# Adding the high and low halves of gathered rows in the same 256 columns of PSUM, in a graph, attention and expert kernel

## The chip, the cores and the metric

One core of one Trainium2 chip runs the whole program. The metric is the device time of one execution in microseconds; of several runs the median is given.

## What is computed

There are 6250 nodes of 256 features and 100000 edges, sorted by their destination. The rows are layer-normed (xn), then a graph convolution (a mean over each node's incoming edges) and a linear attention are added to x, and then a top-1 mixture of eight experts with a capacity. Cut to what matters here:

```python
xn = _layernorm(x)
Wh = xn @ W + b
summed = segment_sum(Wh[edge_src], edge_dst, 6250)
deg = segment_sum(ones(100000), edge_dst, 6250)
gnn = summed / maximum(deg, 1)[:, None]
x = x + gnn + linear_attention(xn)
x = x + experts(_layernorm(x))        # 8 experts, 256 -> 1024 -> 256, top 1
```

## The kernel before, in words

The nodes are worked in 49 tiles of 128 rows. At the start each layer-normed row is written to a table in DRAM as 512 columns of fp16: the row's high half in columns 0 to 255 and its low half (what the high half left over) in columns 256 to 511, both scaled by LO. A row gathered from the table so holds the value as a sum of two.

**The sums.** POOL (GpSimd) gathers 128 rows at a time by an indirect DMA (`gather`, L625), four to a group, and keeps a ring of seven groups. Before it fills a group it waits for `slots`, which PE raises when it is done with a group; when a group has landed POOL reports it (L602, `relayed`). PE (TensorE) adds a group to a tile's sum in `add` (L974 to 990): it waits for `relayed`, multiplies a 128 x 128 one-hot matrix of destinations by each of the group's four gathered blocks into the PSUM bank pA (L984, weights are the one-hot, 512 columns move), counts the edges in pD by one matmul (L987), and after a tile's last group ends the sum with a small matmul (L990) that raises `agg_done`. There are 244 adds over all tiles; a tile has 29 at first and 3 at the end, since the edges' destinations crowd on low node numbers. `sum_start` (L1011, L1012) zeroes pA and pD by a matmul with zeros before a tile, and `sum_rest` (L1026 to 1044) runs the adds in loops whose bounds are in registers, so that the addresses of one-hots and groups are worked out by PE's sequencer at each matmul.

**What DVE and ACT do with a sum.** DVE (VectorE) builds the one-hots: those of a tile's first four adds ahead of the tile (`early`, L1501), further ones as slots come free (`late`, L1475). After `agg_done` it takes the degrees out of pD (`degrees`, L1577 to 1589) and raises `rdeg_ok`. ACT (ScalarE) then reads the high halves' sum, scales it by rdeg and writes it to `ss` (`ready`, L740); DVE adds the low halves' sum, scaled likewise (`combine`, L1591 to 1595), and raises `s_ok`. PE waits for that in `turn_sums` (L1146), and transposes ss for its next step's projection (`project_sum`, L1107).

**Order of the work.** Each engine runs a list written out by hand, step by step, one tile a step; semaphores tie the lists together. Up to about 250 us the keys of the attention are made and tile 0's adds stand between. In steps 0 to 9 PE also attends to pairs of tiles (L1050 to 1079) and DVE's `combine` stands after `place` (L1653 to 1662) and before `attend`, whose first lines make rden (L1560, L1562). From step 10 on a step holds a job of one expert too (`hidden` L1139, with weights that SP's queue loads at L431, and `expert` L1130), and DVE's order is `late`, `degrees`, `next_tile` (the early one-hots), `combine`, `node_out` (L1621), `place`, `plan`, `residual`, `route`, `post` (up to L1705). After the last tile a loop works the rest of the jobs.

Of the kernel before, what the change touches and what calls it, by code (L numbers as in the profile page):

```python
# [8 lines left out]
ALU = mybir.AluOpType  # L9
ACT = mybir.ActivationFunctionType  # L10
# [3 lines left out]
D = 256  # L14
# [6 lines left out]
NT = -(-N // P)  # L21
# [4 lines left out]
RQ = 7  # L26
# [12 lines left out]
OQ = 4  # L39
# [40 lines left out]
def gps_block(nc, x, src, dst, gnn_w, gnn_b, wq, bq, wk, bk, wv, bv, wo, bo,  # L80
# [8 lines left out]
    with ExitStack() as ctx:  # L89
        def sb(name, shape, dt=F32):  # L90
            return ctx.enter_context(nc.sbuf_tensor(name, shape, dt))

        def bank(name):
            return ctx.enter_context(nc.psum_tensor(name, [P, 512], F32))

        def sem(name):
            return ctx.enter_context(nc.semaphore(name))
# [31 lines left out]
        groups = gathered.rearrange("p (r g) d -> p r g d", g=G)  # L129
# [3 lines left out]
        def part_of(n):  # L133
            at[0] += n
            assert at[0] <= x0 + NT * DX, at[0] - x0 - NT * DX
            return shared[:, at[0] - n:at[0]]
# [13 lines left out]
        ss = part_of(D)  # L150
# [31 lines left out]
        zero16, ones16, tri16 = c16[:, 0, :], c16[:, 1, :], c16[:, 2, :]  # L182
        any16 = c16[:, :, :].rearrange("p a b -> p (a b)")
# [20 lines left out]
        onehot = sb("onehot", [P, OQ, G, P], F16)  # L204
# [10 lines left out]
        rdeg = sb("rdeg", [P, 1])  # L215
# [18 lines left out]
        pA = bank("pA")  # L234
# [8 lines left out]
        names = """w_in w_late w_more w_big consts iota_ok ident_ok e_src e_dst e_padded e_f32 e_ps e_copied e_bound e_bt e_lohi  # L243
          e_rowps e_row e_newps e_new e_baseps spans_ok idx_ok x_pad zeroed tab_st rows_z ln_stats ln_std ln_rs ln_nm ln_xn ln_xv
          xt_ps xt_sb ln_hi ln_lo gw_wide gw_sb gc_in gc_ps gc_ok k_ps kb_ok ke_ok kk_ok kv_used gs_ok gt_ps gt_ok
          kvt_ps kvt_ok m_ps ms_ok bg_in slots relayed oh_slots oh_ready oh_late agg_done rdeg_ok ah_ok s_ok xe_in xo_in tb_ok
          q_ps den_ps at_ps at_ok qe_ok qf_ok rd_ok dn_ok rx_ps qn_ok px_ps px_free t_ps t_sb x1_ok st_ok sd_ok nmx_ok ex_ok oh_ok row_ok row_st
          row_stored row_free scat_done plan_ok tail_ok w1a_in w1b_in b2_in b2_ok j_in xj_ok h0_ps h1_ps h_sb y_ps y_sb
          fin_ok fin_sc fin_free dve_c agg_c share_c x1_c tb_c route_c place_c plan_c post_c nodes_ok sp_hold act_hold dve_hold
# [1 line left out]
        S = {n: sem(n) for n in names}  # L251
# [21 lines left out]
        def hold(eng, name):  # L273

            eng.sem_inc(S[name], 1)

        def batch_tiles(i):
            return range(i * NB, min(i * NB + NB, NT))
# [382 lines left out]
        def _(a):  # L661
# [74 lines left out]
            def ready(t):  # L736

                a.wait_ge(S["rdeg_ok"], t + 1)
                a.sem_inc(S["act_hold"], 1)
                a.activation(ss, pA[:, 0:D], ACT.Copy, scale=rdeg[:, 0:1]).then_inc(S["ah_ok"], 1)  # L740

            def count_on(t):

# [115 lines left out]
            n = a.value_load(tail_n, min_val=LEAD, max_val=NX * JOBS)  # L859
# [12 lines left out]
        def _(pe):  # L872
# [19 lines left out]
            for t in range(NT):  # L892
# [13 lines left out]
                if GC_T <= t < GC_T + 5 * DK:  # L906
# [4 lines left out]
                    for i in range(DK):  # L911
                        if w < 2:
                            ins = pe.matmul(pH0[:, (w * DK + k) * NX:(w * DK + k + 1) * NX], turned_w[:, w, i, k * P:(k + 1) * P], gws[:, i, :],
                                            start=(i == 0), stop=(i == DK - 1))
                    if w >= 2:
                        ins = pe.matmul(pH0[:, (2 + w) * NX:(3 + w) * NX], wide_b[:, w - 2, k, :], gws[:, k, :],
                                        start=(k == 0), stop=(k == DK - 1))
# [49 lines left out]
            with pe.register("held") as at_r, pe.register("pair") as pair_r, pe.register("now") as now_r, pe.register("lo") as lo_r, pe.register("mid") as mid_r, pe.register("last") as last_r:  # L967
# [7 lines left out]
                def add(f, final, late=False):  # L975
                    n = pe.snap(f - pe.snap(lo_r))
                    pe.wait_ge(S["relayed"], f + 1)
                    pe.sem_inc(S["pe_hold"], 1)
                    if late:
                        pe.reg_add(pair_r, pair_r, 1)  # L980
                        pe.wait_ge(S["oh_late"], pe.snap(pair_r))
                    for j in range(G):
                        stop = final and j == G - 1
                        m = pe.matmul(pA[:, :], onehot[:, n % OQ, j, :], groups[:, f % RQ, j, :], start=False, stop=stop)  # L984
                        if j == G - 1 and not final:
                            m.then_inc(S["slots"], 1)
                    m = pe.matmul(pD[:, :], ones16, onehot[:, n % OQ, :, :].rearrange("p g n -> p (g n)"), start=False, stop=False)  # L987
                    m.then_inc(S["oh_slots"], 1)
                    if final:
                        pe.matmul(pD[:, 0:1], zero16, any16[:, 0:1], start=False, stop=True).then_inc(S["agg_done"], 1)  # L990
# [6 lines left out]
                def sum_start(w):  # L997

                    lo = pe.snap(w // PACK)
                    pe.reg_mov(now_r, lo)  # L1000
                    pe.reg_mov(lo_r, lo)
                    pe.reg_alu(mid_r, lo_r, EARLY, ALU.add)
                    pe.reg_mov(last_r, lo + w % PACK - 1)
                    at_ = pe.snap(at_r)
                    with pe.If(at_ < lo):
                        with pe.Fori(at_, lo) as f:
                            pe.wait_ge(S["relayed"], f + 1)
                            pe.sem_inc(S["slots"], 1)
                        pe.sem_inc(S["pe_hold"], 1)

                    pe.matmul(pA[:, :], zero16, any16, start=True, stop=False)  # L1011
                    pe.matmul(pD[:, :], zero16, any16, start=True, stop=False)  # L1012
                def sum_some():

# [209 lines left out]
                for k in range(DK):  # L1224
# [3 lines left out]
                    for i in range(DK):  # L1228
                        ins = pe.matmul(pT[:, k * P:(k + 1) * P], wvs[:, i, k * P:(k + 1) * P], gt[:, i, k * P:(k + 1) * P],
                                        start=False, stop=(i == DK - 1))  # L1230
# [26 lines left out]
                n = pe.value_load(tail_n, min_val=LEAD, max_val=NX * JOBS)  # L1257
                with pe.Fori(0, n - 1) as i:
                    j = i + J0
# [14 lines left out]
        def _(v):  # L1274
# [76 lines left out]
            for i in range(BATCHES):  # L1351
                t0, n = i * NB, len(batch_tiles(i))
# [113 lines left out]
            with v.register("pair_v") as pair_r, v.register("first") as first_r, v.register("early_end") as mid_r, v.register("end") as end_r, v.register("first_n") as first_n, v.register("early_n") as mid_n, v.register("size") as size_r, v.register("size_n") as size_n, v.register("used") as used_r, v.register("need") as need_r:  # L1466
# [19 lines left out]
                def load_ends(t):  # L1486

                    v.load((first_n, mid_n, size_n), ends[0:1, :, bass.ds(t, 1)])  # L1488
# [99 lines left out]
                    assert k.n == K["agg_c"]  # L1588
                    v.reciprocal(rdeg[:, :], deg[:, :]).then_inc(S["rdeg_ok"], 1)  # L1589

                def combine(t):  # L1591

                    v.wait_ge(S["ah_ok"], t + 1)
                    hold(v, "dve_hold")
                    v.scalar_tensor_tensor(ss, pA[:, D:2 * D], rdeg[:, 0:1], ss, ALU.mult, ALU.add).then_inc(S["s_ok"], 1)

                def residual(t):

                    k = part("tb_c", t)
                    v.wait_ge(S["rdeg_ok"], t + 1)  # L1600
                    hold(v, "dve_hold")
                    v.wait_ge(S["at_ok"], t + 2)
                    hold(v, "dve_hold")
                    k.mark(v.scalar_tensor_tensor(tg[:, :], gcon[:, 2, :], mask[:, 0:1], xgs[:, t, :], ALU.mult, ALU.add))
                    assert k.n == K["tb_c"]
                    v.scalar_tensor_tensor(tb, bgb, mask[:, 0:1], attended(t), ALU.mult, ALU.add).then_inc(S["tb_ok"], 1)
# [100 lines left out]
                def step(t, planned=True, job=True, pairs=None, three=True):  # L1707

                    inner = not isinstance(t, int)
                    if inner or t < NT:  # L1710
                        late(t)
                        degrees(t, inner or t + 1 < NT)
                    if pairs:
                        if inner or t >= 2:
                            place(t - 2)
                        combine(t)
                        lo, hi = pairs
                        last_pairs = not inner and t == T0 - 1
                        attend(lo, 0)
                        early_part(t + 1, 0)  # L1720
                        attend(lo, 1)
                        early_part(t + 1, 1)
                        if last_pairs:
                            early_part(t + 1, 2)
                            early_part(t + 1, 3)
                            attend((NT - 1) // 2, 0)
                            keep(NT - 1, (NT - 1) // 2 * 16 + 16, 0)
                        else:
                            attend(lo + 1, 0)
                            early_part(t + 1, 2)  # L1730
                            attend(lo + 1, 1)
                            early_part(t + 1, 3)
                            if three:
                                attend(lo + 2, 0)
                                attend(lo + 2, 1)
                        load_ends(t + 2)
                    elif inner or t + 1 < NT:
                        next_tile(t)
                    if not pairs and (inner or t < NT):
                        combine(t)  # L1740
                    if inner or 1 <= t <= NT:
                        node_out(t - 1)
                    if not pairs:
                        place(t - 2)
                    if planned:
                        plan(t - T0 + LEAD, 1.0 if isinstance(t, int) and t == END - 1 else float(P))
                    if inner or t >= 1:
                        v.sem_inc(S["px_free"], 1)
                    if inner or t < NT:
                        residual(t)  # L1750
                    if inner or 1 <= t <= NT:
                        route(t - 1)
                    if job:
                        post(t - T0 - 1)
# [77 lines left out]
                n = v.value_load(tail_n, min_val=LEAD, max_val=NX * JOBS)  # L1832
# [34 lines left out]
```

## Time and profile before

| what | us |
|---|---|
| runs | 1465.05, 1457.47, 1464.01 |
| median | 1464.01 |
| profiled execution | 1455.72 |
| its span in the trace | 1454.0 |
| PE busy in it | 1131.4 (78%) |
| POOL busy | 949.1 (65%) |
| DVE busy | 861.9 (59%) |
| ACT busy | 558.2 (38%) |

The mean granted clock of TensorE over the span is 0.925 of full speed. Busy times are sums over stages with different limits, and none of the engines is busy throughout; so the tables of stages and of waits are what to read. The clock of a row is read from how long the same matmul takes: 1.03 us for an add's four matmuls at 2.4 GHz.

### The profile page before, as it was taken

How to read it: one execution, taken by the hardware profiler on the slowest of the kernel's cores; microseconds unless marked ns; L12 is line 12 of the kernel's file. 1: busy time of each engine (PE TensorE's matmuls, PEld its weight loads, DVE VectorE, ACT ScalarE, POOL GpSimd, SP SyncE). 2: the span in 40 equal slices, each digit the busy share in tenths (PEclk: the TensorE clock that was granted, in tenths of full speed). 3: DMA queues.
4: the chain of work that ended last, by engine and by line, in shares of the span. 5: the costliest groups of instructions: out<-in, count | busy, mean ns of one | idle time of the engine just before them, and what ended most of it. 6: DMA issues, size and time to landing. Idle time of an engine off the chain costs nothing.

```text
span 1454.0 us, 33328 instructions
## 1 busy us (share of the span) xinstructions
PE 1131.4 (78%) x5962; PEld 784.3 (54%) x5963; DVE 861.9 (59%) x3202; ACT 558.2 (38%) x1460; POOL 949.1 (65%) x969
## 2 busy tenths in 40 slices
PE   3679776777788778778587787888787888886995
PEld 2467554443444444355355554665565665565885
DVE  6754332434445555666465666677777777776454
ACT  4832211122233334343242443454454445444342
POOL 5547776777776776677677677776767757614611
PEclk9599997979999999899888999999999999998898
DMA  7593333444454455455545555555555645635662
GB/s 246 180 287 95 103 103 106 116 145 118 142 152 140 143 157 175 135 168 157 160 148 160 167 167 160 158 157 188 170 164 166 205 157 170 198 93 172 197 193 81
DMA packets 141728, 228.89 MB, mean 157 GB/s; under 512 B 29855, under 2 KB 86723, under 8 KB 141618
## 3 DMA queue, kind: packets, MB, share of 16 engines
q0 software_dynamic: 42800, 115.65, 26.4%
q1 hardware_dynamic: 97454, 111.65, 24.8%
q14 instruction: 91, 0.75, 0.2%
q10 hardware_dynamic: 1364, 0.54, 0.2%
q8 instruction: 19, 0.31, 0.1%
HBM read 194.65 MB, written 34.81 MB: 158 GB/s over the span
## 4 chain that ended last, share of the span: by engine, by line
issue 26%; PE 24%; POOL 22%; DVE 12%; DMA 5%; DVEq 3%; ACT 2%; POOLq 2%; SPq 1%; ACTq 0%; PEldq 0%
POOL shared L625 21%; PE pA L984 5%; PE pH L1139 4%; PE pY L1130 4%; PE pQ L1050 2%; DMA shared<-in_L_ffn_b_dram 2%; DMA shared<-in_x_dram 1%; PE pY L1079 1%; PE pY L1077 1%; DMA shared<-in_L_ffn_w_dram 1%; PE pD L987 1%; DVEq L1488 1%; PE pX L1107 1%; PE pH L1060 1%; PE pH L961 1%
## 5 line engine op out<-in xcount | busy, mean ns | idle before, releaser
L625 POOL DMA_INDIRECT shared<-table,idx x784 | 800.6, 1021 | 313.1 <-issue 259.7
L984 PE MATMUL pA<-shared,onehot 128*128 x976 | 273.7, 406 | 187.6 <-POOLq L602 94.4
L984 PEld LDWEIGHTS pA<-shared,onehot 128*128 x976 | 97.1, 99 | 356.5 <-issue 309.2
L1130 PE MATMUL pY<-w2s,shared 128*128 x832 | 203.6, 400 | 19.2 <-issue 14.0
L1139 PE MATMUL pH<-shared 128*128 128x128 f32 x1664 | 195.2, 275 | 8.7 <-DMA shared<-in_L_ffn_w_dram 8.7
L1139 PEld LDWEIGHTS pH<-shared 128*128 128x128 f32 x1664 | 193.7, 192 | 13.1 <-DMA shared<-in_L_ffn_w_dram 10.7
L1130 PEld LDWEIGHTS pY<-w2s,shared 128*128 128x128 f32 x832 | 161.6, 200 | 45.6 <-issue 24.0
L740 ACT ACTIVATE shared<-pA,rdeg 128x256 f32<-128x256 f32 x49 | 23.3, 475 | 338.8 <-DVE rdeg L1589 338.8
L812 ACT ACTIVATE shared<-pH,b1s 128x128 f32<-128x128 f32 x416 | 117.0, 373 | 90.8 <-PE pH L1139 81.5
L1577 DVE CUSTOM_DVE_ANT_1 pD<-pD,ident 128x512 f32<-128x512 f32 x49 | 34.3, 700 | 148.4 <-PE pD L990 138.6
L576 POOL DMA_INDIRECT rows<-rows_sb,row_at x49 | 52.0, 1061 | 82.8 <-issue 81.2
L987 PE MATMUL pD<-onehot,c 128*128 x244 | 98.7, 404 | 0.0
L550 POOL DMA_INDIRECT out_dram<-xts,jtok x52 | 52.0, 1000 | 69.3 <-issue 69.3
L1501 DVE TENSOR_TENSOR onehot<-node_ids,dst_t 128x2048 f16 (+1 forms) x39 | 89.6, 2297 | 8.4 <-issue 8.4
L750 ACT ACTIVATE shared<-pQ,bqs 128x128 f32<-128x128 f32 x196 | 60.4, 359 | 75.4 <-PE pQ L1050 69.8
L1475 DVE TENSOR_TENSOR onehot<-node_ids,dst_t 128x512 f32 (+1 forms) x65 | 45.1, 694 | 55.2 <-PE pD L987 44.5
L1107 PE MATMUL pX<-wgs,shared 128*128 128x264 f32 x196 | 66.6, 470 | 8.7 <-issue 6.4
L1050 PE MATMUL pQ<-xts,wqs 128*128 (+1 forms) x392 | 60.1, 300 | 10.9 <-ACT shared L750 10.7
L777 ACT ACT_TABLE_LOAD x49 | 62.9, 1283 | 0.9
L784 ACT ACT_TABLE_LOAD x49 | 62.9, 1283 | 0.3
L1050 PEld LDWEIGHTS pQ<-xts,wqs 128*128 128x128 f32 x392 | 51.9, 206 | 20.2 <-issue 19.8
L715 ACT ACTIVATE w2s<-w2s 128x256 f32<-128x256 f32 x49 | 20.4, 416 | 107.2 <-DVE w2s L1454 105.8
(278 smaller groups left out, 1784.8 us busy)
## 6 DMA issues: line engine op xcount, KB each, us to landing
shared<-in_L_ffn_w_dram SPq DMA_DIRECT2D x104, 512.0 KB
shared<-table,idx POOLq DMA_INDIRECT x784
w2s<-in_L_ffn_w_dram SPq DMA_DIRECT2D x8, 1024.0 KB
rows<-rows_sb SPq DMA_DIRECT2D x7, 1040.0 KB, 14.8
shared<-rows SPq DMA_DIRECT2D x52, 130.0 KB
shared<-in_L_ffn_b_dram SPq DMA_DIRECT2D x52, 128.0 KB
shared<-in_x_dram SPq DMA_DIRECT2D x12, 512.0 KB, 8.8
table<-w2s SPq DMA_DIRECT2D x12, 512.0 KB, 3.7
```

The costliest lines, as they stand in the source:

```text
L625: g.indirect_dma_start(gathered[:, s * G + j, :], None, table[:, :], bass.IndirectOffsetOnAxis(ap=idx[:, q * G + j:q * G + j + 1], axis=0) ...
L750: ins = a.activation(out_[:, k * P:(k + 1) * P], pQ[:, k * P:(k + 1) * P], f, bias=bqs[:, k:k + 1])
L777: a.activation(sd[:, 0:1], sc[:, 1:2], ACT.Sqrt, bias=eps[:, 0:1]).then_inc(S["sd_ok"], 1)
L784: a.activation(lg[:, 1, :], lg[:, 0, :], ACT.Exp, bias=sc[:, 4:5], accum_out=sc[:, 5:6]).then_inc(S["ex_ok"], 1)
L812: ins = a.activation(hs[:, h * FC // 2 + c, :], ph[:, c * P:(c + 1) * P], ACT.Relu, bias=b1s[:, bass.ds(e * FC + h * FC // 2 + c, 1)])
L984: m = pe.matmul(pA[:, :], onehot[:, n % OQ, j, :], groups[:, f % RQ, j, :], start=False, stop=stop)
L987: m = pe.matmul(pD[:, :], ones16, onehot[:, n % OQ, :, :].rearrange("p g n -> p (g n)"), start=False, stop=False)
L1050: ins = pe.matmul(pQ[:, m * P:(m + 1) * P], wqs[:, k, m * P:(m + 1) * P], xts[:, bass.ds(t, 1), k, :].rearrange("p t n -> p (t n)"), start ...
L1107: ins = pe.matmul(pX[:, 0:GW], st[:, m * P:(m + 1) * P], wgs[:, m, :], start=(m == 0), stop=(m == DK - 1))
L1130: ins = pe.matmul(pY[:, 0:D], hs[:, c, :], w2s[:, bass.ds(e * FC * D + c * D, D)], start=(c == 0), stop=(c == FC - 1))
L1139: ins = pe.matmul((pH0, pH1)[h][:, c * P:(c + 1) * P], w1b[:, h, k, c * P:(c + 1) * P], xjt[:, k * P:(k + 1) * P], start=(k == 0), stop=(k ...
L1501: v.tensor_tensor(onehot[:, :, :, :].rearrange("p q g n -> p (q g) n"), nodes_of(t).rearrange("p (a n) -> p a n", a=1).broadcast_to([P, EA ...
```

## The change

pA uses columns 0 to 255 alone. Each gathered block is multiplied in two matmuls with the same one-hot, first its high half's columns and then its low half's, both added up in the same 256 columns. The zeroing matmul of pA covers 256 columns. ACT's scaled copy (L740) so has the whole sum, and raises `s_ok` itself; `combine` and the semaphore `ah_ok` are gone.

```diff
@@ ready, on ACT
-                a.activation(ss, pA[:, 0:D], ACT.Copy, scale=rdeg[:, 0:1]).then_inc(S["ah_ok"], 1)
+                a.activation(ss, pA[:, 0:D], ACT.Copy, scale=rdeg[:, 0:1]).then_inc(S["s_ok"], 1)
@@ add, on PE
                     for j in range(G):
                         stop = final and j == G - 1
-                        m = pe.matmul(pA[:, :], onehot[:, n % OQ, j, :], groups[:, f % RQ, j, :], start=False, stop=stop)
+                        for h in range(2):
+                            m = pe.matmul(pA[:, 0:D], onehot[:, n % OQ, j, :], groups[:, f % RQ, j, h * D:(h + 1) * D],
+                                          start=False, stop=stop and h == 1)
@@ sum_start, on PE
-                    pe.matmul(pA[:, :], zero16, any16, start=True, stop=False)
+                    pe.matmul(pA[:, 0:D], zero16, any16[:, 0:D], start=True, stop=False)
                     pe.matmul(pD[:, :], zero16, any16, start=True, stop=False)
@@ on DVE
-                def combine(t):
-
-                    v.wait_ge(S["ah_ok"], t + 1)
-                    hold(v, "dve_hold")
-                    v.scalar_tensor_tensor(ss, pA[:, D:2 * D], rdeg[:, 0:1], ss, ALU.mult, ALU.add).then_inc(S["s_ok"], 1)
-
@@ step, on DVE
                         if inner or t >= 2:
                             place(t - 2)
-                        combine(t)
                         lo, hi = pairs
...
                         next_tile(t)
-                    if not pairs and (inner or t < NT):
-                        combine(t)
                     if inner or 1 <= t <= NT:
                         node_out(t - 1)
```

On PE, the last of a group's four blocks in an add; an ISA row computes addresses, onehot is the matmul's weights, and shared stands for the gathered group. Before:

```order
L984 ISA
L984 MATMUL pA<-shared,onehot 128x512
L987 REGISTER_ALU
L987 MATMUL pD<-onehot,c 128x512
L1030 REGISTER_ALU
```

And with the change:

```order
L985 ISA
L985 MATMUL pA<-shared,onehot 128x256
L985 ISA
L985 MATMUL pA<-shared,onehot 128x256
L989 REGISTER_ALU
L989 MATMUL pD<-onehot,c 128x512
L1032 REGISTER_ALU
```

The block's one matmul of 512 columns has become two of 256, the second with an address row of its own; since each of the four blocks is so, the way to the count matmul (L989 now) is four pairs longer.

On DVE, from the degrees to the node's row, in a step that holds an expert's job. Before:

```order
L1589 RECIPROCAL rdeg<-deg 128x1 [waits agg_c]
L1500 ISA
L1501 TENSOR_TENSOR onehot<-node_ids,dst_t 128x2048
L1488 TENSOR_LOAD ends
L1595 SCALAR_TENSOR_TENSOR shared<-pA,rdeg,shared 128x256 [waits ah_ok]
L1621 TENSOR_TENSOR rows_sb<-pX,shared 128x256 [waits tb_ok,tb_c,row_stored,row_free,px_ps]
```

And with the change:

```order
L1591 RECIPROCAL rdeg<-deg 128x1 [waits agg_c]
L1502 ISA
L1503 TENSOR_TENSOR onehot<-node_ids,dst_t 128x2048
L1490 TENSOR_LOAD ends
L1617 TENSOR_TENSOR rows_sb<-pX,shared 128x256 [waits tb_ok,tb_c,row_stored,row_free,px_ps]
```

The addition between the load of the ends and the node's row is gone, with its wait for ACT; nothing takes its place.

## Rows read from the trace of the kernel before

**Rows 1.** The page's chain that ended last: share of the span by engine.

```profile
issue 26%; PE 24%; POOL 22%; DVE 12%; DMA 5%; DVEq 3%; ACT 2%; POOLq 2%; SPq 1%; ACTq 0%; PEldq 0%
```

**Rows 2.** PE's timeline, 1247.5 to 1256: start, us, line, operation, count [idle before, releaser].

```profile
1249.12 1.03 PE L984 MATMUL pA<-shared,onehot 128*128 x4 [0.72 <-POOLq L602]
1249.99 0.38 PE L987 MATMUL pD<-onehot,c 128*128 x1
1250.77 1.03 PE L984 MATMUL pA<-shared,onehot 128*128 x4 [0.41 <-issue]
...
1253.85 0.17 PE L990 MATMUL pD<-c 128*128 128x1 f16 x1
```

**Rows 3.** Timeline of PE's weight loads, 717 to 719.5.

```profile
717.24 0.55 PEld L984 LDWEIGHTS pA<-shared,onehot 128*128 x4 [0.90 <-issue]
```

**Rows 4.** Line 984, 1250.3 to 1251.5: durations in ns (least, median, most).

```profile
L984 PEldq FUSED_REGOPS  x5: 51/74/230, 1250.4 to 1251.1; - x5
L984 PEld LDWEIGHTS pA<-shared,onehot x4: 95/95/96, 1250.8 to 1251.2; 128*128 x4
```

**Rows 5.** Timeline, 700 to 732: an add's matmuls at the low clock level.

```profile
727.98 1.89 PE L984 MATMUL pA<-shared,onehot 128*128 x4 [3.18 <-POOLq L602]
```

**Rows 6.** Line 984 by stage: PE busy (matmuls), PEld, granted clock, DMA share, GB/s.

```profile
111.00:250.00 139.00, 31.64 (x116) 11.39 (x116) 0.94 0.36 103
250.00:640.00 390.00, 94.52 (x320) 32.93 (x320) 0.92 0.49 144
640.00:912.00 272.00, 64.97 (x224) 22.43 (x224) 0.89 0.51 159
912.00:1119.00 207.00, 44.30 (x168) 16.18 (x168) 0.98 0.54 169
1119.00:1302.00 183.00, 38.28 (x148) 14.14 (x148) 1.00 0.54 168
```

**Rows 7.** Waits, 111 to 250: us in total, times, longest us.

```profile
PE pA L984 <- POOLq L602: 23.4, 10, 5.8
```

**Rows 8.** Waits, 250 to 640.

```profile
POOL shared L625 <- PE pA L984: 19.2, 17, 3.7
PE pA L984 <- POOLq L602: 18.5, 12, 3.8
...
PE pA L984 <- DVE onehot L1475: 10.1, 9, 1.6
```

**Rows 9.** Waits, 640 to 912.

```profile
PE pA L984 <- POOLq L602: 47.8, 15, 6.7
```

**Rows 10.** Waits, 912 to 1119.

```profile
PE pH L1139 <- DMA shared<-in_L_ffn_w_dram: 7.2, 3, 3.4
...
PE pA L984 <- POOLq L602: 3.3, 3, 2.1
```

**Rows 11.** Waits, 1119 to 1302.

```profile
PE pH L1139 <- DMA shared<-in_L_ffn_w_dram: 3.7, 2, 2.8
```

**Rows 12.** Line 1595, the addition on DVE: durations in ns (least, median, most).

```profile
L1595 DVE SCALAR_TENSOR_TENSOR shared<-pA,rdeg,shared x49: 471/478/485, 248.3 to 1307.5; 128x256 f32<-128x256 f32 x49
```

**Rows 13.** DVE's timeline in the pair stage, 477 to 479.

```profile
477.76 0.48 DVE L1595 SCALAR_TENSOR_TENSOR shared<-pA,rdeg,shared 128x256 f32<-128x256 f32 x1 [0.28 <-DVE row_at L1662]
478.16 0.16 DVE L1560 TENSOR_SCALAR rden<-pH 128x8 f32<-128x8 f32 x1
```

**Rows 14.** PE's timeline, 1140 to 1238.5: the last matmuls of three tiles' sums.

```profile
1143.55 0.17 PE L990 MATMUL pD<-c 128*128 128x1 f16 x1
...
1158.69 0.17 PE L990 MATMUL pD<-c 128*128 128x1 f16 x1
...
1237.87 0.17 PE L990 MATMUL pD<-c 128*128 128x1 f16 x1
```

**Rows 15.** DVE's timeline, 1241 to 1243: the degrees of the tile ended at 1237.87.

```profile
1241.82 0.70 DVE L1577 CUSTOM_DVE_ANT_1 pD<-pD,ident 128x512 f32<-128x512 f32 x1 [0.54 <-issue]
```

**Rows 16.** The chain of waits, 1225 to 1246: start, us, what.

```profile
1229.42 0.48 DVE shared L1595
```

More of the change, by code:

```diff
@@ L245, in gps_block @@
           xt_ps xt_sb ln_hi ln_lo gw_wide gw_sb gc_in gc_ps gc_ok k_ps kb_ok ke_ok kk_ok kv_used gs_ok gt_ps gt_ok
-          kvt_ps kvt_ok m_ps ms_ok bg_in slots relayed oh_slots oh_ready oh_late agg_done rdeg_ok ah_ok s_ok xe_in xo_in tb_ok
+          kvt_ps kvt_ok m_ps ms_ok bg_in slots relayed oh_slots oh_ready oh_late agg_done rdeg_ok s_ok xe_in xo_in tb_ok
           q_ps den_ps at_ps at_ok qe_ok qf_ok rd_ok dn_ok rx_ps qn_ok px_ps px_free t_ps t_sb x1_ok st_ok sd_ok nmx_ok ex_ok oh_ok row_ok row_st
```

## Prediction

> **What bounds the kernel now.** I read the chain of waits first, since it names the engines on the way to the end: PE's work is 24% of it, "issue" (an engine busy with its own instruction stream) 26%, POOL 22%, DVE 12% [rows 1]. No engine bounds the whole program, so the change must be priced stage by stage. Next comes PE's timeline through one tile's adds, because the change doubles the matmuls there. An add is four matmuls of 512 columns (L984) and one count matmul (L987). The count starts 0.87 us after the first matmul, so the array takes 0.217 us for each, 1.08 us for five; yet the next add starts 1.65 us after the first (1250.77 against 1249.12), and 0.41 us of idle "issue" stands before it [rows 2]. The array is done and waits: PE's instruction stream paces an add. The weight loads show the pace inside: four take 0.55 us from the first's start to the last's end [rows 3], and one lasts 95 ns [rows 4], so they start (0.55 - 0.095)/3 = 0.151 us apart. Between two of them the sequencer computes addresses, 74 ns at the median, 51 at the least [rows 4]. At the low clock level (1.2 GHz) four matmuls last 1.89 us instead of 1.03 [rows 5]; there the array paces.
>
> Last, the adds and the waits by stage say where a slower add is felt. 29 adds stand in 111 to 250 us, 80 to 640, 56 to 912, 42 to 1119 and 37 to 1302 (matmuls divided by four) [rows 6], 244 in all; none stand in the tail. PE waits for POOL's gathers 23.4 us in the first of these stages [rows 7], 18.5 in the second [rows 8], 47.8 in the third [rows 9], 3.3 in the fourth [rows 10]. So POOL leads in the first and the third. In the second POOL itself stands 19.2 us, 17 times, until PE frees a slot [rows 8]: there PE leads. In the last two neither waits much for the other.
>
> **The change, part by part.** *Each add has four more pairs of weight load and matmul.* The array sees the same columns: 8 x 256 = 4 x 512. The sequencer sees four more pairs, each with an address instruction of its own. A pair now costs 151 ns, of which 74 are its address instruction and 77 the rest. In a new pair the one-hot's address is already known and only the second half of the group is addressed, so I give it the shortest address instruction of the view, 51 ns: 77 + 51 = 128 ns, **4 x 0.128 = 0.51 us an add**, 1.65 to 2.16 us. The bounds: nothing, if the array paces after all (its 1.08 us stay), and 4 x 0.151 = 0.60 if the new pairs are like the old. I take 0.51, nearer the upper one, because the 0.41 us of idle array [rows 2] shows that the sequencer is already the later of the two.
>
> Here a rule speaks for the other end. The Trainium skill, "TensorE: Matmul & The Clock Gate", section "Wait — 56ns, not 53.3ns?", has back-to-back warm matmuls start columns / 2.4 GHz plus about 2.5 ns apart. By it a pair of 256 columns costs 2.5 ns more than one of 512: an estimate of 0.01 us an add and 2.4 us in all, where my price comes to 125. The 0.217 us of five consecutive matmuls agrees with it; the 1.65 us between adds does not, since it holds 0.57 us in which no column starts (1.65 - 1.08; the row's 0.41 counts from the last matmul's end instead).
>
> *By stage.* 111 to 250: 29 x 0.51 = 15 us, under the 23.4 that PE waits for POOL: nothing. 250 to 640: 80 x 0.51 = 40.8. The waits for POOL stand with the first long tiles and take up at most what the adds before them lose; I take 12 of their 18.5. Nine waits for DVE's one-hots (10.1 us [rows 8]) end just after the add before them, so a later PE takes some of them up; I take 3.5. Less about 5 for the addition that falls away (below), PE is about 20 us late at 640. What counts there is POOL's lateness, as POOL leads next. Its gathers wait for PE's slots already, so most passes on; between nothing and 20 I take **16**, leaving 4 for the lead that the ring of seven groups gives. 640 to 912: 56 x 0.51 = 28.6, under 47.8 of waits for POOL: **nothing**, and the 16 stay. 912 to 1119: 42 x 0.51 = 21.4, less 7.2 of waits for expert weights [rows 10] and 3.3 for POOL, both of which a later PE finds ended: **+11**. 1119 to 1302: 37 x 0.51 = 18.9, less 3.7 of weight waits [rows 11] and less what DVE now holds PE up: 15.2, less 6.6, **+8.6**. The 6.6 come from the tiles' ends: 15.14 us from one to the next at 1143.55, 15.98 from 1237.87 to 1253.85 [rows 2, 14], three adds each. The later tile is DVE's step, not PE's: DVE begins a tile's degrees at 1241.82 [rows 15], 3.8 us after PE's last matmul there ended, at 1237.87 + 0.17. With 1.53 us more PE needs about 16.6, which again makes PE the later; the 0.9 to 1.1 us that it waits today, in six or seven tiles, is taken up.
>
> *The addition on DVE falls away.* 49 times 478 ns [rows 12], 23.4 us of DVE. It counts only where DVE is on the path. In the pair stage it runs at 477.76, after row_at and before rden's addition, for which PE's next matmuls wait [rows 13]: about 0.5 us a tile in ten tiles, the 5 above. In the last stage the chain runs through it [rows 16], and it would be worth 0.48 a tile, were PE not the later by then. Elsewhere DVE waits for PE and it is worth nothing. The sum is then ready when ScalarE's one pass ends, ahead of DVE's one-hots rather than behind them; who waits for it is PE's transposes, and only in the last tiles.
>
> *The rest.* Zeroing pA takes half the columns: between nothing and 49 x 0.11 = 5 us by the array's pace; I take nothing, as the add behind it stands 0.72 us longer for POOL [rows 2]. ScalarE's instruction is the same. No wait is added. After the last add DVE's lag is gone: -1 us.
>
> Sum: 16 + 11 + 8.6 - 1 = **+34.6**, on the profiled execution's 1455.7 us. The runs' median, 1464.0, is 8.3 above that execution; I add the same: **1464.0 + 34.6 = 1499 us**.
>
> **The rivals.**
> (a) *The array paces, or the sequencer's extra work hides.* Then an add costs the same and only the gains stay: 5 in the pair stage, 0.48 a tile in the last ten or so, perhaps 1 at the end: 8 to 11 less, **1454**. It decides if four more pairs fit in the 0.57 us without columns per add, that is if that idle time is a fixed delay after the array's end. For it: the five matmuls of an add follow each other without a gap. Against it: the "issue" before the next add. The skill's rule above gives this case, with 2.4 us back.
> (b) *POOL's ring takes up the second stage.* PE's 20 us there don't reach the gathers; only the late stages cost: 11 + 8.6 - 1 = 19, **1483**. For it: 47.8 us of waits behind it. Against it: 19.2 us in which POOL already waits for slots.
> (c) *Both small.* A price of about 0.15 us an add, as where the low clock makes the array pace, against the gains of (a): **within 7 us of 1464**.
> (d) *Less is taken up.* If the waits move instead of shrinking, because gathers and weights start later too, all 215 adds after 250 us cost: 215 x 0.51 = 110, less 5: **1569**; halfway to that from my sum is 1534.
> That the change isn't in the program is no rival: the order of PE's instructions shows the eight pairs, and DVE's the gap.
>
> **How the numbers follow.** My forecast has 0.60: the idle time before each add is the plainest row here. (a) 0.12, (b) 0.14, (c) 0.08, (d) 0.06. The forecast's own range, with 0 to 20 us passed to POOL and 0.60 us an add (48 - 20.5 = 27.5, 14.7, 11.9, -1: 53), is 1483 to 1517. The range I give, 1460 to 1540, takes in (b), (c) but for its edge, and the lower half of (d); it leaves out (a). A measurement tells 0.5%, 7.3 us, from no change: 1456.7 to 1471.3. Faster is (a), 0.12; same is (c), 0.08; slower the rest, 0.80.
>
> **What would show it.** The line of the adds then has 1952 matmuls, weight loads as many, an add starts about 2.16 us after the one before it instead of 1.65, and at the high clock the idle "issue" before it grows. PE's waits for POOL from 640 to 912 should shrink by half or more, POOL's waits for PE's slots from 250 to 640 should grow well over 19 us, DVE should again wait for PE at each tile's end from 1220 on, and a tile of three adds there take about 16.6 us. If adds still follow each other in 1.65 us, the price is wrong and (a) holds. If they take 2.16 and the time is not up, the waits took up more than I let them.

## The result, and the profile after

The changed kernel takes **1498.35 us**, the median of ten runs (1495.38 to 1513.20), against 1461.24 before, also of ten: 1.027 times as long, with a 95% interval of 1.024 to 1.0299, or 37.1 us. The three runs that stood ahead of the prediction had put the kernel before at 1464.0. The profiled execution took 1500.02 us, its span 1498.3. The two spans lie 44.3 us apart, more than the medians, because the profiled execution before was 5.5 us under its median and the one after 1.7 over: 44.3 - 5.5 - 1.7 = 37.1.

The chain that ended last, from the page of the changed kernel, by engine; [rows 1] had PE at 24%, POOL at 22% and DVE at 12%:

```profile
PE 40%; issue 23%; POOL 18%; DMA 7%; DVE 5%; POOLq 2%; ACT 2%; SPq 1%; DVEq 1%; ACTq 0%
```

PE has gained 16 points; DVE has lost 7, POOL 4 and "issue" 3. PE's timeline through the three adds and the end of one tile's sum, and the end of the next, answers to [rows 2, 14]:

```profile
1280.92 1.26 PE L985 MATMUL pA<-shared,onehot 128*128 x8 [0.41 <-issue]
...
1283.05 1.28 PE L985 MATMUL pA<-shared,onehot 128*128 x8 [0.65 <-issue]
1284.16 0.38 PE L989 MATMUL pD<-onehot,c 128*128 x1
1285.58 1.30 PE L985 MATMUL pA<-shared,onehot 128*128 x8 [1.04 <-issue]
1286.71 0.38 PE L989 MATMUL pD<-onehot,c 128*128 x1
1286.92 0.17 PE L992 MATMUL pD<-c 128*128 128x1 f16 x1
...
1303.45 0.17 PE L992 MATMUL pD<-c 128*128 128x1 f16 x1
```

The adds start 2.13 and 2.53 us apart, where they started 1.65 and 1.99 us apart before ([rows 2]; the third of that tile starts at 1252.76). The eight matmuls now take 1.11 us from the first's start to the count's where four took 0.87, though the columns are the same: they start about 0.14 us apart, and 256 columns need 0.108 (half of the 0.217 in a row of 512). PE's weight loads show where the rest of the 0.48 us is. The count's load, before and with the change:

```profile
1249.78 0.10 PEld L987 LDWEIGHTS pD<-onehot,c 128*128 128x128 f16 x1
...
1281.99 0.10 PEld L989 LDWEIGHTS pD<-onehot,c 128*128 128x128 f16 x1
```

It stood 0.67 us behind the add's first load (1249.11), ahead of the array, and stands 1.08 us behind it now (1280.91). So 0.41 of the 0.48 us lie between those two loads, where the new pairs are. A tile of three adds takes 16.53 us from end to end (1303.45 - 1286.92) where it took 15.14 with PE ahead and 15.98 with DVE behind. The address instructions of one such add (least, median, most, in ns) are nine, at least five of them no longer than 46 ns; [rows 4] had five with a median of 74:

```profile
L985 PEldq FUSED_REGOPS  x9: 46/46/224, 1285.2 to 1286.5; - x9
```

And DVE in the last stage stands ready when PE ends a tile, instead of 3.8 us late as in [rows 15]; its wait before the degrees has the releaser PE:

```profile
1287.31 0.70 DVE L1579 CUSTOM_DVE_ANT_1 pD<-pD,ident 128x512 f32<-128x512 f32 x1 [1.61 <-PE pD L992]
```

The waits by stage (in total, times, longest), over the same tiles as in [rows 7 to 11], which now end at 253, 666, 937, 1159 and 1353 us. First stage, second (three rows), third, fourth, and two of the fifth:

```profile
PE pA L985 <- POOLq L602: 18.0, 6, 5.6
...
POOL shared L625 <- PE pA L985: 39.2, 13, 10.6
PE pA L985 <- POOLq L602: 20.5, 16, 3.9
...
PE pA L985 <- DVE onehot L1477: 4.1, 3, 1.4
...
PE pA L985 <- POOLq L602: 19.0, 9, 4.2
...
PE pA L985 <- POOLq L602: 3.1, 5, 0.7
...
DVE pD L1579 <- PE pD L992: 20.0, 11, 3.5
...
PE pA L985 <- POOLq L602: 1.3, 2, 0.7
```

In the second stage POOL waits 39.2 us for PE's slots, twice what it did; in the third PE's waits for POOL fall from 47.8 to 19.0; the waits for expert weights (7.2 and 3.7 us before) are gone from the fourth and fifth. So in the third stage, and with the weights, the slower adds ate the waits; in the second, fourth and fifth PE's waits for POOL stayed about as they were, and in the second the slower adds pushed POOL back.

Where the time went is read off the ends of tiles 10, 24 and 48. Before, from PE's timeline:

```profile
622.84 0.17 PE L990 MATMUL pD<-c 128*128 128x1 f16 x1
...
911.81 0.21 PE L990 MATMUL pD<-c 128*128 128x1 f16 x1
...
1302.01 0.17 PE L990 MATMUL pD<-c 128*128 128x1 f16 x1
```

And of the changed kernel:

```profile
648.22 0.17 PE L992 MATMUL pD<-c 128*128 128x1 f16 x1
...
936.79 0.21 PE L992 MATMUL pD<-c 128*128 128x1 f16 x1
...
1353.04 0.17 PE L992 MATMUL pD<-c 128*128 128x1 f16 x1
```

The lateness is 25.4 us at tile 10, 25.0 at tile 24 and 51.0 at tile 48, and 44.3 at the end: plus 25 in the pair stage, nothing while POOL leads, plus 26 in the last two stages, and 6.7 given back in the tail. (Traces of the same instructions differ too: up to tile 24 PE's instructions in split_end, below, are those of before, and its tile 24 ends 9.5 us later. The 25 us stand in the traces of three kernels, the changed one, split_keep and split_early.)

### The profile page after: what moved, and what is told of

It is laid out like the page before. It is cut to its first block, busy times and chain, and to the rows that moved or that the text cites. A ratio compares the mean times of both kernels' runs of the same rounds, so it can differ in the third digit from the quotient of the medians.

```text
span 1498.3 us, 36158 instructions
## 1 busy us (share of the span) xinstructions
PE 1183.7 (79%) x6938; PEld 879.6 (59%) x6939; DVE 828.2 (55%) x3153; ACT 557.3 (37%) x1460; POOL 954.6 (64%) x969
## 4 chain that ended last, share of the span: by engine, by line
PE 40%; issue 23%; POOL 18%; DMA 7%; DVE 5%; POOLq 2%; ACT 2%; SPq 1%; DVEq 1%; ACTq 0%
POOL shared L625 17%; PE pA L985 11%; PE pY L1132 8%; PE pH L1141 7%; DMA shared<-table,idx 4%; PE pX L1109 2%; PE pQ L1052 2%; PE pD L989 2%; DMA shared<-in_x_dram 1%; PE pH L961 1%; PE pY L1081 1%; PE pY L1079 1%; DMA shared<-in_L_ffn_b_dram 1%; PE pH L1062 1%; DVE w2s L1326 1%
## 5 line engine op out<-in xcount | busy, mean ns | idle before, releaser
L985 PE MATMUL pA<-shared,onehot 128*128 x1952 | 330.8, 300 | 191.2 <-issue 124.9
L985 PEld LDWEIGHTS pA<-shared,onehot 128*128 x1952 | 196.1, 100 | 354.4 <-issue 274.1
L740 ACT ACTIVATE shared<-pA,rdeg 128x256 f32<-128x256 f32 x49 | 23.2, 474 | 408.1 <-DVE rdeg L1591 408.1
L576 POOL DMA_INDIRECT rows<-rows_sb,row_at x49 | 56.7, 1156 | 98.0 <-issue 98.0
L989 PE MATMUL pD<-onehot,c 128*128 x244 | 100.7, 413 | 0.0
L1109 PE MATMUL pX<-wgs,shared 128*128 128x264 f32 x196 | 70.5, 494 | 15.8 <-issue 13.9
L1109 PEld LDWEIGHTS pX<-wgs,shared 128*128 128x128 f32 x196 | 42.7, 241 | 34.2 <-issue 28.4
```

The lines of the kernel that those rows point to most:

```text
L985: m = pe.matmul(pA[:, 0:D], onehot[:, n % OQ, j, :], groups[:, f % RQ, j, h * D:(h + 1) * D], start=False, stop=stop and h == 1)
L1109: ins = pe.matmul(pX[:, 0:GW], st[:, m * P:(m + 1) * P], wgs[:, m, :], start=(m == 0), stop=(m == DK - 1))
```

## The experiments

My theory: PE's sequencer, not its array, paces an add; the four added pairs cost 0.51 us, and what of it shows is settled stage by stage. Against it: that the array paces (a), that POOL's ring takes the early part up (b), that every add costs wherever it stands (d). Rival (c), a price of about 0.15 us an add, falls with the 0.48 and 0.54 us of the rows above. Distances are to the runs of the kernel before that were made beside each kernel, whose medians go from 1457.75 to 1461.24.

**split_keep** makes the eight matmuls, but into separate halves of pA, and keeps DVE's addition:

```diff
-                        m = pe.matmul(pA[:, :], onehot[:, n % OQ, j, :], groups[:, f % RQ, j, :], start=False, stop=stop)
+                        for h in range(2):
+                            m = pe.matmul(pA[:, h * D:(h + 1) * D], onehot[:, n % OQ, j, :], groups[:, f % RQ, j, h * D:(h + 1) * D],
+                                          start=False, stop=stop and h == 1)
```

> Eight matmuls of 256 columns an add as in the change, but into separate halves of pA, with DVE's addition kept: the price of the four more pairs alone. If PE's sequencer paces an add, it starts about 2.17 us after the one before instead of 1.65, and the program takes about 5 us more than the changed kernel, which has the addition's gain in the pair stage: about 1503. If the array paces, an add takes 1.65 as before and the program 1461.

Measured: 1499.87 us, 1.029 of before (1.0262 to 1.0317). Its tiles 10, 24 and 48 end at 648.97, 935.40 and 1351.57, as those of the changed kernel. The whole loss comes from the pairs, and not from adding both halves into the same columns. The addition on DVE, kept here, makes no difference that can be told: 41.5 us above its before against 37.1, with intervals that overlap and don't rule out the 5 I gave it. The trace does speak against those 5: they were to come from the pair stage, and tile 10 ends within 0.8 us of the changed kernel's. DVE, with its addition, starts on the degrees 0.2 us after PE at every tile's end.

**no_comb** leaves DVE's addition (the low halves' sum) out of the kernel before and lets ACT raise s_ok; the matmuls stay.

```diff
-                a.activation(ss, pA[:, 0:D], ACT.Copy, scale=rdeg[:, 0:1]).then_inc(S["ah_ok"], 1)
+                a.activation(ss, pA[:, 0:D], ACT.Copy, scale=rdeg[:, 0:1]).then_inc(S["s_ok"], 1)
...
-                        combine(t)
```

> Four matmuls of 512 columns as before, but DVE's addition is left out (the low halves' sum is not used): the addition's gain alone. By my theory it counts in the pair stage (about 5 us, of which some is lost in the waits for POOL) and from 1220 us on, where DVE holds PE up (3 us, and 2 to 3 in the tail): 8 to 11 us less, about 1452. If the addition lies beside other work everywhere: 1461.

Measured: 1443.72, 0.9915 (0.9885 to 0.9945), 14.6 us less by the medians and 8 to 17 by the interval, which reaches the 8 to 11 that I gave it. None of it comes from the pair stage: its tile 10 ends 1 us before that of the kernel before and its tile 24 1 us after. By tile 48 it is 6.4 us ahead, and at the end 14.3; of the 7.9 us between, 6.9 lie behind the last degrees, where the trace of before is the longest of all (below). In the last tiles PE's ends of tiles are 15.0 us apart, where [rows 2, 14] have 15.98:

```profile
1280.63 0.17 PE L990 MATMUL pD<-c 128*128 128x1 f16 x1
...
1295.63 0.17 PE L990 MATMUL pD<-c 128*128 128x1 f16 x1
```

So up to tile 48 the addition is worth something only where DVE is the later engine, and in the changed kernel it no longer is.

**hi_only** is no_comb with half the columns in each of the four matmuls (and in the zeroing of pA, as in the changed kernel):

```diff
-                        m = pe.matmul(pA[:, :], onehot[:, n % OQ, j, :], groups[:, f % RQ, j, :], start=False, stop=stop)
+                        m = pe.matmul(pA[:, 0:D], onehot[:, n % OQ, j, :], groups[:, f % RQ, j, 0:D], start=False, stop=stop)
```

> As no_comb (DVE's addition and the low halves left out), and each of the four matmuls moves 256 columns instead of 512: the same instructions, half the columns. If the sequencer paces an add, the time is that of no_comb within 3 us. If the array paces, each add is 4 x 0.108 = 0.43 us shorter, which over the stages where PE leads gives 20 to 35 us less than no_comb.

Measured: 1454.57, 0.9983 (0.9958 to 1.0008): 11 us *more* than no_comb. Half the columns give nothing, which speaks against rival (a); but neither theory had the loss. PE's timeline, late in the program:

```profile
1101.19 0.78 PE L984 MATMUL pA<-shared,onehot 128*128 x4 [0.38 <-issue]
1101.81 0.38 PE L987 MATMUL pD<-onehot,c 128*128 x1
1102.85 0.74 PE L984 MATMUL pA<-shared,onehot 128*128 x4 [0.66 <-issue]
```

The adds start 1.66 us apart with half the columns, as with all of them, and the count lasts 0.38 us, as at the high level in [rows 2]: the columns don't pace, and (a) falls. What is worse is the clock. Line 984 of hi_only in the second to fifth stage (the granted clock of the whole stretch is the third figure from the end):

```profile
253.00:640.00 387.00, 73.13 (x304) 30.97 (x304) 0.78 0.46 140
640.00:912.00 272.00, 47.58 (x232) 22.59 (x232) 0.86 0.50 157
912.00:1119.00 207.00, 32.69 (x168) 16.15 (x168) 0.90 0.54 172
1119.00:1302.00 183.00, 28.09 (x144) 13.84 (x144) 0.94 0.54 172
```

And of no_comb:

```profile
253.00:640.00 387.00, 93.11 (x320) 32.54 (x320) 0.94 0.48 145
640.00:912.00 272.00, 66.38 (x223) 22.74 (x224) 0.89 0.50 158
912.00:1119.00 207.00, 44.10 (x170) 16.07 (x168) 0.99 0.54 172
1119.00:1302.00 183.00, 38.28 (x148) 14.15 (x148) 1.00 0.53 167
```

Over the whole span the granted clock was 0.86 to 0.87 in all ten runs of hi_only and 0.92 to 0.93 in those of no_comb. That it causes the 11 us was not tested.

**static4** puts four more pairs, whose addresses are fixed (zeros times a constant of 256 columns), into each add of the kernel before:

```diff
-                        m = pe.matmul(pA[:, :], onehot[:, n % OQ, j, :], groups[:, f % RQ, j, :], start=False, stop=stop)
+                        m = pe.matmul(pA[:, :], onehot[:, n % OQ, j, :], groups[:, f % RQ, j, :], start=False, stop=stop and False)
+                        m = pe.matmul(pA[:, 0:D], zero16, any16[:, 0:D], start=False, stop=stop)
```

> The kernel before with four more pairs in each add that need no address instruction: zeros times a constant of 256 columns, added to pA, so that the values stay. By my split of a pair (77 ns besides its address instruction) an add becomes 4 x 0.077 = 0.31 us longer, 1.96, and the program about 1484. If only address instructions cost time: 1461. If a pair costs 128 ns whatever its addresses: about 1503, as split_keep.

Measured: 1466.17, 1.0057 (1.0032 to 1.0081), a third of what I gave it. PE's timeline through a tile's three adds:

```profile
1098.35 0.39 PE L984 MATMUL pA<-shared,onehot 128*128 x1 [0.28 <-issue]
1098.57 0.27 PE L985 MATMUL pA<-c 128*128 128x256 f16 x1
1098.68 0.38 PE L984 MATMUL pA<-shared,onehot 128*128 x1
...
1099.66 0.38 PE L988 MATMUL pD<-onehot,c 128*128 x1
1100.02 0.39 PE L984 MATMUL pA<-shared,onehot 128*128 x1
...
1102.02 0.39 PE L984 MATMUL pA<-shared,onehot 128*128 x1 [0.31 <-issue]
```

The adds start 1.67 and 2.00 us apart, in the kernel before 1.65 and 1.99 (1252.76 follows 1250.77 there): four pairs more cost the sequencer nothing. The array runs 1.31 us without a gap where it ran 0.87. So my split of a pair is wrong. It is not 77 ns of pair and 51 or 74 of address instruction; the whole 0.13 to 0.15 us stands or falls with the address instruction. Where the program's 7.8 us arise was not tested; its trace is 7.3 us late at tile 10.

**split_early, split_mid and split_end** are split_keep in tiles 0 to 10, 11 to 24 and 25 to 48 alone: `add` is told by its step whether to make one matmul or two, and PE's loop over the steps is parted in two at step 24.

```diff
-                        m = pe.matmul(pA[:, :], onehot[:, n % OQ, j, :], groups[:, f % RQ, j, :], start=False, stop=stop)
+                        for h in range(2 if two else 1):
+                            c = slice(h * D, (h + 1) * D) if two else slice(0, 2 * D)
+                            m = pe.matmul(pA[:, c], onehot[:, n % OQ, j, :], groups[:, f % RQ, j, c], start=False, stop=stop and c.stop == 2 * D)
```

> The kernel before with eight matmuls of 256 columns an add (into separate halves of pA, DVE's addition kept) in tiles 0 to 10 alone, 104 of the 244 adds; the others as before. My theory: PE's lateness in the pair stage goes on to POOL and stays, as it did in the changed kernel's trace (25 us late at tile 10, 25 at tile 24): about 1483. If POOL's ring takes it up and the waits for POOL from 640 to 912 swallow it (rival b): at most 5 us more than before, 1463.

Measured: 1482.74, 1.0155 (1.0113 to 1.0197), 23.4 us more. Its tiles 10 and 24 end at 648.43 and 938.51, 25.6 and 26.7 us late: the lateness goes to POOL whole, through the third stage and to the end (25.7 us between the spans). POOL's waits for PE in the second stage:

```profile
POOL shared L625 <- PE pA L986: 43.9, 15, 10.6
```

Rival (b) falls.

> The same in tiles 11 to 24 alone, 61 adds, where PE waits for POOL 47.8 us. My theory: 61 x 0.52 = 32 us of PE's time disappear in these waits; the time stays within 4 us of before, 1458 to 1463. If every add costs its 0.52 us wherever it stands (rival d): 1490.

Measured: 1460.47, 1.0015 (0.9989 to 1.004), 1.1 us more. In the third stage PE still has half of its waits for POOL, so rival (d) falls too:

```profile
PE pA L986 <- POOLq L602: 23.4, 11, 4.4
```

> The same in tiles 25 to 48 alone, 79 adds. My theory: 79 x 0.52 = 41 us less 11 of weight waits, 5 of waits for POOL and 6.6 of waits for DVE, and 4 given back in the tail as DVE no longer lags: 14 to 19 more, about 1475. If every add costs (rival d): 1499. If DVE's step of 16.0 us hides them in the last tiles and weights in the others: 1460.

Measured: 1483.61, 1.0154 (1.0101 to 1.0207), 24.3 us more, above the 14 to 19 that I expected, though the interval (15 to 30) reaches into them. The ends of its tiles 24 and 48:

```profile
921.33 0.21 PE L992 MATMUL pD<-c 128*128 128x1 f16 x1
...
1337.87 0.17 PE L992 MATMUL pD<-c 128*128 128x1 f16 x1
```

Between the two it loses 26.3 us against the kernel before, as the changed kernel does (26.0). The three parts sum to 48.8 where split_keep took 41.5; their intervals, 4 to 8 us each to either side, are too wide to make anything of that.

**first_after** is the changed kernel with the addresses of an add's pairs worked out ahead of the wait for the group:

```diff
                     n = pe.snap(f - pe.snap(lo_r))
+                    for j in range(G):
+                        pe.lower_ap(onehot[:, n % OQ, j, :], for_matmul_weights=True)
+                        for h in range(2):
+                            pe.lower_ap(groups[:, f % RQ, j, h * D:(h + 1) * D])
+                    pe.lower_ap(onehot[:, n % OQ, :, :].rearrange("p g n -> p (g n)"))
                     pe.wait_ge(S["relayed"], f + 1)
```

> The changed kernel with the addresses of an add's eight pairs and of its count worked out in one go, ahead of the wait for the group, so that no address instruction stands between its matmuls. static4 showed that a pair without one costs the sequencer nothing. If that holds for pairs whose addresses are in registers too, the eight matmuls follow each other at the array's pace (0.108 us), an add starts 1.4 to 1.7 us after the one before, the 0.52 us are gone and what no_comb gained stays: 1435 to 1450, faster than both kernels. If the price lies in fetching addresses from registers, pairs still start 0.128 us or more apart and the time stays near 1490.

Measured: 1454.52, 0.9982 (0.9953 to 1.0011). Of the changed kernel's 37 us nothing is left. PE's timeline:

```profile
1209.31 1.03 PE L990 MATMUL pA<-shared,onehot 128*128 x8 [1.00 <-issue]
1210.18 0.38 PE L994 MATMUL pD<-onehot,c 128*128 x1
1210.93 1.03 PE L990 MATMUL pA<-shared,onehot 128*128 x8 [0.37 <-issue]
1211.80 0.38 PE L994 MATMUL pD<-onehot,c 128*128 x1
1212.87 1.03 PE L990 MATMUL pA<-shared,onehot 128*128 x8 [0.69 <-issue]
```

The same eight matmuls, from the same registers, take 0.87 us to the count's start, 0.109 each: the array's pace, and that of four before. The adds start 1.62 and 1.94 us apart instead of 2.13 and 2.53. This settles the cause of the loss: not the pairs, not registers as addresses, but an address instruction in front of each pair. (Between these two adds PE's sequencer works six address instructions ahead of the wait, 74 ns each at the median, where the changed kernel had nine; what their place and what their number give is not told apart.) The time misses the 1435 to 1450 that I expected: it is not faster than the kernel before beyond its interval, though DVE's addition is gone here as in no_comb. Where no_comb's gain went is not shown.

**first_before** does the same to the kernel before (the same lines, with one address a block).

> The kernel before with the same: the addresses of four pairs and of the count worked out ahead of the wait for the group. If the address instructions pace an add, it starts 1.3 to 1.5 us after the one before instead of 1.65. POOL leads in two of the stages and DVE in the last, so less shows: 1442 to 1454, and more than first_after takes, since DVE's addition is still there. If address instructions cost the same wherever they stand: 1459.

Measured: 1461.73, 1.0039 (1.0014 to 1.0063): a miss, slightly slower. The adds do start 1.4 us apart, and at tile 8 PE is 5.9 us ahead of the kernel before, but by tile 16 it has nothing left of that, as POOL leads; and late it waits for DVE, 4 us behind.

**span_first_after and span_before** move the load of the next tile's span ahead of the expert's hidden layer, where PE has matmuls queued:

```diff
+                    if inner or t + 1 < NT:
+                        sum_next(load_span(t + 1))
                     if work:
                         hidden(t - T0)
...
-                        sum_start(load_span(t + 1))
+                        sum_start()
```

> first_after, and PE's sequencer loads the next tile's span of groups ahead of the expert's hidden layer, where it has matmuls queued, instead of behind the transposes, where PE waits for it. If the sequencer is what PE's tiles wait for, a tile's first add starts about 1 us earlier after pA's zeroing from tile 11 on, a tile of three adds takes what DVE's step without the addition takes, 15.5 us, and the time is 1432 to 1446: faster than the kernel before by more than 0.5%. If only matmuls and transfers pace PE: 1455, as first_after.

> The kernel before with the same move of the span's load and nothing else. From 640 to 912 POOL leads and from about tile 38 on DVE's step of 16.0 us with its addition, so PE's shorter way can show only between: 1448 to 1458, less than span_first_after gains. If the sequencer's work lies beside the matmuls anyway: 1459.

Measured: 1456.0, 0.9977 (0.9953 to 1.0001), and 1462.61, 1.0008 (0.9977 to 1.0039). Both miss. PE does become quicker: a tile of three adds takes 13.76 us in span_first_after, where first_after has 14.88 for the same tile.

```profile
1135.84 0.17 PE L997 MATMUL pD<-c 128*128 128x1 f16 x1
...
1149.60 0.17 PE L997 MATMUL pD<-c 128*128 128x1 f16 x1
```

But a PE that is quicker still gains nothing in this kernel: from tile 25 on DVE is often late behind it, by up to 5 us. No kernel here that adds up both halves beats the kernel before by more than its measurement can tell.

## Why it came out as predicted, and where it did not

*The price of an add: right in size, wrong in its parts.* Predicted 0.51 us; a tile of three adds went from 14.93 us (1128.62 to 1143.55, where PE still leads) to 16.53, 0.53 an add, and from start to start two adds became 0.48 and 0.54 longer. But the split behind it, 77 ns for a pair and 51 or 74 for its address instruction, failed: static4's pairs cost the sequencer nothing and first_after's pairs run at the array's pace. The price belongs to the address instruction with the hand-over behind it. That the sum came out all the same is because each new pair had one.

*The rule that speaks for the other end.* Matmuls of 256 columns start 0.109 us apart in first_after and 0.14 in the changed kernel. By the Trainium skill, "TensorE: Matmul & The Clock Gate", section "Wait — 56ns, not 53.3ns?", an estimate for them is 109.2 ns (256 / 2.4 GHz and 2.5 ns). first_after agrees with it, the changed kernel doesn't: the rule is of matmuls back to back, and here an address instruction stood between them.

*111 to 250 us: nothing predicted.* 3.3 us late at its end in the trace, though PE's waits for POOL there kept 18.0 us. That is within what traces differ by: no_comb and split_end, whose adds there are those of before, are 3.7 and 3.0 us late.

*250 to 640: the term that missed most.* I had PE 20 us late and 16 passed to POOL. Measured were 25.4 at tile 10, 3.3 of them from the stage before, and all of it passed; split_early alone gives 23.4 in the runs. Nearly every part was off, and the errors cancel in part. From the end of tile 0 to that of tile 10 the 75 adds' matmuls took 17.6 us more (89.35 and 106.95) and the idle "issue" before them 14.8 (22.5 and 37.3): 0.43 us an add, not 0.51. One reason is the clock: with matmuls of 1.89 us, the low level of [rows 5], an add starts 2.11 us after the one before (at 614.69 in the trace of before) and 2.15 with the change (at 539.27), since the array paces there. The waits for POOL, of which I let 12 us be taken up, stayed (18.5 and 18.9). Those for one-hots gave 6.0 and not 3.5. That makes 26.8, where 22.1 were measured; the other 4.7 lie in PE's other work and waits. The 5 us for DVE's addition in the pair stage are not there: split_keep, with the addition, ends tile 10 within 0.8 us of the changed kernel, and no_comb gains 1 us. And the 4 us of lead in POOL's ring were none: POOL waited for PE already.

*640 to 912: nothing predicted, nothing found.* 25.0 us late at the end as at the start, split_mid 1.1 us. The waits for POOL kept 19.0 of 47.8, and a PE that needs 29 us more for its adds loses them there.

*912 to 1302: predicted 11 and 8.6, together 19.6; found 26.0.* The weight waits were taken up as I had it (none left). The waits for POOL, 3.3 us of the 19.6's deductions, were not (3.1 are left). The price was 0.53 rather than 0.51: 79 x 0.02 = 1.6. DVE went from late to waiting as predicted, and a tile takes 16.53 against 16.6. That makes 24.5; the other 1.5 us I can't place.

*The tail: predicted -1, found -6.7.* Three of it are DVE's lag at the last tile (3.3 us before, 0.2 after). The rest belongs in part to the trace of before: from the last degrees on it takes 148.5 us, and 141.6 to 146.6 in the traces of the twelve other kernels of this study. I hold it for scatter between executions; that wasn't tested.

So the total, +34.6 predicted and +37.1 measured, rests on a right mechanism (the sequencer paces an add, and the stage decides what shows), and on errors that partly cancel: 15.4 us too little up to tile 48 and 5.7 us too little given back, while the two profiled executions stand 7.2 us further apart than the medians. That the forecast of 1499 lies within 1 us of the median is luck besides: it started from 1464.0, and the kernel before was 1461.24 in the runs of the result.

## What to carry to other kernels

Before more and smaller matmuls are put into a loop whose addresses are in registers, look between the matmuls for address instructions: a start-to-start time above the columns' is their sign (idle "issue" ahead of an add alone is not; first_after kept 0.37 to 1.00 us of it), and working the addresses out in one go ahead of the loop's wait took the whole price away here. A gain on one engine is to be priced against the stage as it is after the change: DVE's addition was worth 8 to 17 us in the kernel before, where DVE is the later engine at the end, and nothing that can be told from noise once the same change had made PE the later. And in a kernel where three engines lead in turn, a slower one shows where it leads (split_early, split_end) and not where another does (split_mid), and a quicker PE (first_before and the two span runs) gained nothing, since another engine was then the later.

## What the runs showed of the hardware that I had not expected

- A weight load and matmul of fixed addresses between two pairs with address instructions costs PE's sequencer no time that shows: adds start 1.67 us apart with eight pairs (static4) as with four (1.65).
- Halving the columns of an add's matmuls at the same number of instructions (hi_only against no_comb) went with a lower granted clock in every stage, 0.78 against 0.94 from 253 to 640 us, and with 11 us more in all. Fewer columns made the program slower here; that the clock is the cause of all 11 is argued, not shown.
